# Two layer norms and a rounding move to ScalarE, the feed-forward's low half to VectorE

## The chip, the core and the metric

The kernel runs on one core of one Trainium2 chip. The metric is the device time of one execution in microseconds. The profile is one execution taken by the hardware profiler on that core. In its rows PE is TensorE (matmul), PEld its weight loads, DVE VectorE, ACT ScalarE, POOL GpSimd and SP the engine that issues the transfers. L466 is line 466 of the kernel before.

## The reference

A decoder layer with three sublayers over 8 sequences of 256 tokens and 512 features, each followed by a residual and a layer norm. The weights are made ternary first, which is a setup of its own.

```python
# 1 mixer: h = rmsnorm(x); every bitlinear rounds its input to 8 bits with a scale per token
xp = bitlinear(rmsnorm(x, norm_w), input_proj_w)          # 512 -> 1024
xc = depthwise_conv1d(xp, conv_w, conv_b, 2)
dt = clip(softplus(bitlinear(xc, dt_proj_w)), .001, 1)    # 1024 -> 1024
b_t, c_t = clip(bitlinear(xc, x_proj_w), -5, 5)           # 1024 -> 2 x 1024
alpha = exp(clip(dt * A, -10, 0)); prefix = cumprod(alpha)
hseq = prefix * cumsum(dt * b_t / prefix_shift)
x = layernorm(x + x + bitlinear(silu(hseq * tanh(c_t)), out_proj_w))
# 2 weighted average over time (wkv), with x as the keys and the context as the values
x = layernorm(x + wkv(time_decay, time_first, x, ctx))
# 3 feed-forward, ternary weights, its output rounded to 4 bits with one scale for all
x = layernorm(x + fp4(ternary(gelu(ternary(x, W1) + b1), W2) + b2))
```

## The kernel before, in words

Each engine has an instruction stream of its own, written out by hand; semaphores named in the code order them (`wait(eng, signal, b, k)` waits until the k-th increment for batch b). An engine runs its stream strictly in order, so an instruction that waits holds up everything behind it. After a setup (the weights are loaded, summed, made ternary) and a prologue, a body is run ten times less one: body b, 1 to 9, does several batches at once, each in another stage. It has the products, the recurrence and the scans of batch b+1, the projection and convolution of b+2, the mixer's output, norm and keys of b, and the second norm and the feed-forward of b-1. `at(step, b, ...)` leaves a step out where its batch does not exist, so bodies 1 to 5 are full and 6 to 9 get emptier. Then a last pass does the third norm.

The steps that matter here, with the lines of the kernel before:

- `x_quantised` (L934 to L946, VectorE): from the largest absolute value of each token a scale (four small instructions), then the rounding of batch b+2 in two passes of 512 columns and one of 1024.
- `mixer_out` on VectorE adds the residual and takes the statistics (L1081, L1084). `mixer_rsqrt` on GpSimd makes the reciprocal root of the variance (L464 adds the epsilon, L466 is the power). `mixer_norm` on VectorE (L1102) applies it: two passes of 512 columns. TensorE's and ScalarE's `keys` follow.
- `mixed`, `mixed_rsqrt` and `mixed_norm` (L1132, L464/L466, L1138) are the same for the second norm. From its output TensorE transposes, ScalarE makes the half `hi` in `x2_high` (L693), VectorE the rest in `x2_low` (L1144), and the feed-forward starts.
- The feed-forward goes in 8 quarters-of-a-quarter q, two blocks of 256 hidden columns each. `hidden(q)` on TensorE (L1498); `gelu(q)` on ScalarE (L704), which then scales `h` in place (L712) and casts it to `hh` in half precision (L714); `hidden_low(q)` on GpSimd (L459) makes `hl = h - hh`; `output(q)` on TensorE (L1510) needs both. TensorE's `output(q)` stands behind `hidden(q + 2)`, and ScalarE's scaling of q waits for `output(q - 2)`, which frees the buffer.
- `conv_scales` on VectorE (L974) reduces what TensorE has transposed in `conv_tokens` (L1393), and `conv_rounded` on ScalarE (L602) uses it.
- `y_rounded` (L665, ScalarE) rounds the mixer's y, with a scale from VectorE's `y_scales` (L1071 to L1076). `alpha` (L641) is an exponential whose table has to be loaded before it.

## Time and profile before

| what | value |
|---|---|
| median of 3 runs | 1047.35 us (1045.24 to 1050.54) |
| the profiled execution | 1044.89 us, its span 1043.1 us |
| busy in the span: VectorE | 806.0 us, 77%, 1274 instructions |
| ScalarE | 669.8 us, 64%, 929 instructions |
| TensorE matmul / weight load | 628.5 us, 60% / 468.9 us, 45% |
| GpSimd | 148.0 us, 14%, 151 instructions |
| TensorE's mean granted clock | 0.823 |

A busy share is a mean over setup, bodies and last pass, so the table ranks the engines and no more; what a change is worth at one place is read from the timeline of that place. A row of a timeline gives the start and length in microseconds, the engine, the line, what is written from what, and in brackets how long the engine was idle before and which instruction ended that.

### The profile page before, as it was taken

Reading aid. Unit: us, or ns where it says so; the run is one execution under the profiler, and the core shown is the slowest. Engines: PE = TensorE matmul, PEld = TensorE weight load, DVE = VectorE, ACT = ScalarE, POOL = GpSimd, SP = SyncE. Lnnn points to the kernel's source line nnn. Section 1 sums busy time; section 2 is a strip of 40 time slices with the busy share of each in tenths; the row PEclk is TensorE's granted clock in tenths of the full one; section 3 lists DMA queues with packets and bytes.
Section 4 is the critical chain, followed back from the end, with each engine's and each line's share of the span. In section 5 each row is a group of like instructions: output and inputs, shape, how many; then the busy total and the mean of one; then the engine's idle time right before and its main releaser. Section 6 shows DMA issues by size and latency. Waiting matters only on the chain.

```text
span 1043.1 us, 12507 instructions
## 1 busy us (share of the span) xinstructions
PE 628.5 (60%) x4290; PEld 468.9 (45%) x4298; DVE 806.0 (77%) x1274; ACT 669.8 (64%) x929; POOL 148.0 (14%) x151
## 2 busy tenths in 40 slices
PE   0304352152625778967887896888679877686600
PEld 0203242142514665755665565566557644454400
DVE  0834878979887799999989999999899988443155
ACT  7776836368424667957776785877678666474432
POOL 1100000010000103112210311121031023121211
PEclk9956676576865899989998998999899988797955
DMA  8600514001000200020002002000100200205035
GB/s 355 270 0 1 200 62 161 1 0 40 22 0 1 81 1 1 2 101 1 1 27 75 2 0 101 0 0 11 71 0 0 82 0 1 81 1 201 21 128 194
DMA packets 18398, 59.88 MB, mean 57 GB/s; under 512 B 1712, under 2 KB 1712, under 8 KB 15280
## 3 DMA queue, kind: packets, MB, share of 16 engines
q1 hardware_dynamic: 18352, 59.29, 15.3%
q8 instruction: 26, 0.43, 0.2%
q14 instruction: 20, 0.16, 0.0%
HBM read 46.70 MB, written 12.58 MB: 57 GB/s over the span
## 4 chain that ended last, share of the span: by engine, by line
DVE 34%; PE 25%; issue 19%; ACT 17%; POOL 2%; DMA 2%; DVEq 0%; SPq 0%; ACTq 0%; POOLq 0%
PE big L1352 8%; PE pair L1510 5%; PE hid L1498 5%; ACT work L533 3%; DVE work L1046 3%; DVE work L1052 3%; DVE work L994 2%; DVE work L1059 2%; DVE sm L1071 2%; DVE sm L974 1%; PE two L1462 1%; DVE work L882 1%; PE two L1432 1%; DMA work<-y_dram 1%; ACT work L596 1%
## 5 line engine op out<-in xcount | busy, mean ns | idle before, releaser
L1498 PE MATMUL hid<-work,w_late 128*128 128x256 f16 x1024 | 139.6, 296 | 28.4 <-ACT work L704 26.0
L1498 PEld LDWEIGHTS hid<-work,w_late 128*128 128x128 f16 x1024 | 107.2, 106 | 57.0 <-ACT work L704 31.4
L1510 PE MATMUL pair<-w_late,work 128*128 128x512 f16 x512 | 123.3, 387 | 9.0 <-POOL work L459 8.8
L1352 PE MATMUL big<-work,w_x 128*128 128x256 bf16 x1024 | 123.4, 281 | 5.1 <-DVE work L994 5.1
L1352 PEld LDWEIGHTS big<-work,w_x 128*128 128x128 fp8e4 x1024 | 103.4, 101 | 20.2 <-issue 5.6
L459 POOL TENSOR_TENSOR work<-work 128x512 f16<-128x512 f32 x64 | 86.5, 1352 | 166.0 <-ACT work L714 166.0
L994 DVE TENSOR_TENSOR work<-big,work 128x512 f32<-128x512 f32 x96 | 62.6, 682 | 23.0 <-PE big L1352 22.2
L1510 PEld LDWEIGHTS pair<-w_late,work 128*128 128x128 f16 x512 | 50.7, 100 | 62.4 <-POOL work L459 11.4
L704 ACT ACTIVATE work<-hid,pk,sc 128x256 f32<-128x256 f32 x128 | 65.3, 556 | 12.5 <-PE hid L1498 6.4
L712 ACT ACTIVATE work<-work,sc 128x512 f32<-128x512 f32 x64 | 46.2, 723 | 35.8 <-PE pair L1510 33.9
L464 POOL TENSOR_SCALAR sm<-sm 128x2 f32<-128x2 f32 x16 | 7.7, 484 | 428.7 <-DVE sm L1084 428.7
L1352 PE MATMUL big<-work,w_dt 128*128 128x256 bf16 x512 | 65.2, 291 | 5.0 <-issue 4.3
L1352 PE MATMUL big<-work,w_in 128*128 128x256 bf16 x256 | 39.0, 319 | 44.2 <-DVE work L994 30.2
L596 ACT ACTIVATE work<-work,pk 128x256 f32<-128x256 f32 x64 | 37.6, 588 | 37.9 <-DVE work L953 26.3
L1352 PEld LDWEIGHTS big<-work,w_dt 128*128 128x128 fp8e4 x512 | 53.6, 105 | 16.4 <-issue 7.2
L665 ACT ACTIVATE work<-two,rnd,sm 128x1024 f32<-128x1024 f32 x16 | 19.3, 1204 | 59.9 <-DVE sm L1075 59.9
L1352 PEld LDWEIGHTS big<-work,w_in 128*128 128x128 bf16 x256 | 27.8, 113 | 54.9 <-issue 23.5
L1462 PE MATMUL two<-ident,work 128*128 128x128 f32 x128 | 23.3, 342 | 40.8 <-ACT work L665 22.0
L602 ACT ACTIVATE work<-two,rnd,sm 128x1024 f32<-128x1024 f32 x16 | 19.3, 1204 | 42.3 <-DVE sm L978 42.3
L1052 DVE TENSOR_TENSOR_SCAN work<-work 128x256 f32<-128x256 f32 x64 | 45.3, 769 | 0.0
L1000 DVE TENSOR_SCALAR work<-work 128x1024 f32<-128x1024 f32 x48 | 43.8, 913 | 1.7
L1393 PE MATMUL two<-ident,work 128*128 128x128 f32 x128 | 22.5, 332 | 34.9 <-DVE work L967 20.5
(183 smaller groups left out, 1503.0 us busy)
## 6 DMA issues: line engine op xcount, KB each, us to landing
work<-x SPq DMA_DIRECT2D x16, 512.0 KB, 5.4
work<-w SPq DMA_DIRECT2D x8, 1024.0 KB, 4.7
work<-wx SPq DMA_DIRECT2D x7, 1024.0 KB, 23.9
w_late<-wdt SPq DMA_DIRECT2D x4, 1024.0 KB, 13.8
work<-ctxt SPq DMA_DIRECT2D x8, 512.0 KB, 4.1
x_dram<-work SPq DMA_DIRECT2D x8, 512.0 KB, 3.2
y_dram<-work SPq DMA_DIRECT2D x16, 256.0 KB, 2.0
work<-x_dram SPq DMA_DIRECT2D x8, 512.0 KB, 5.8
```

The source lines that it names most:

```text
L459: g.tensor_tensor(hl[:, o], h[:, o], hh[:, o], ALU.subtract).then_inc(hl_done.sem, 1)
L533: s.activation(junk, raw[name][c // 2][:, (c % 2) * CH // 2:(c % 2 + 1) * CH // 2], ACT.Abs, accum_out=part[name][:, c:c + 1]).then_inc(ab ...
L596: s.activation(xc[:, m], xp[:, m, 0:T], ACT.Identity, scale=pcol("cw", TAPS * m), bias=pcol("cb", m)).then_inc(tap0_done.sem, 1)
L704: s.activation(h[:, m % 4], hid[i][:], ACT.Gelu, bias=pcol("b1", m), scale=a1_scale).then_inc(gelu_done.sem, 1)
L712: s.activation(h[:, o:o + 2], h[:, o:o + 2], ACT.Identity, scale=hscale).then_inc(hs2_done.sem, 1)
L994: t.tensor_tensor(dst[:, 2 * k:2 * k + 2], big[use % NB][:], rows_of(area[r], 2), ALU.mult)\
L1000: t.tensor_scalar(s, s, high, low, ALU.min, ALU.max).then_inc((zc_done, bc_done, cc_done)[n].sem, 1)
L1052: t.tensor_tensor_scan(ah[:, m], al[:, m], ah[:, m], initial=0.0, op0=ALU.mult, op1=ALU.max)\
L1352: last = t.matmul(big[use % NB][:, j], w[:, k, n0 + j * P:n0 + (j + 1) * P], rhs[:, k], start=(k == 0), stop=(k == kn - 1))
L1462: last = t.transpose(two[:, m * T + i * P:m * T + (i + 1) * P], x1[:, i, m * P:(m + 1) * P], ident[:])
L1498: last = t.matmul(hid[i][:], w1v[:, k, m * P:(m + 1) * P], part_[:, k], start=(k == 0 and n == 0), stop=(k == KD - 1 and n == 1))
L1510: last = t.matmul(pair[i][:], part_[:, o, i * P:(i + 1) * P], w2v[:, m], start=(m == 0 and n == 0), stop=(m == KH - 1 and n == 1))
```

## The change

Four things change. `mixer_norm`, `mixed_norm` and the two passes of the rounding (now `x_rounded`) become activations on ScalarE with a scale and a bias per token. As ScalarE computes scale times x plus bias, `rsqrt` on GpSimd gets two more small operations: the negated mean and its product with the reciprocal root. `gelu` no longer scales `h` in place: one activation casts scale times `h` directly to `hh`. And `hidden_low` goes from GpSimd to VectorE, as one instruction that scales `h` and subtracts `hh`. The steps get new places in the streams; the four small instructions of `x_quantised` move up in VectorE's.

```diff
                 wait(pool, rst_v, b)
                 g.tensor_tensor(rst, rst, cst[:, 2:4], ALU.pow).then_inc(rst_done.sem, 1)
-            def hidden_low(b, q):
-                wait(pool, hh_done, b, q + 1)
-                o = slice(2 * (q % 2), 2 * (q % 2) + 2)
-                g.tensor_tensor(hl[:, o], h[:, o], hh[:, o], ALU.subtract).then_inc(hl_done.sem, 1)
-            def rsqrt(b, ready, mv, rs, mid, done, eps):
+            def rsqrt(b, ready, mv, rs, nm, mid, done, eps):
                 wait_apart(pool, pool_held, ready, b)
                 g.tensor_scalar(rs, mv[:, :, 1], 1.0, eps, ALU.mult, ALU.add).then_inc(mid.sem, 1)
-                wait(pool, mid, b)
+                g.tensor_scalar(nm, mv[:, :, 0], -1.0, 0.0, ALU.mult, ALU.add).then_inc(mid.sem, 1)
+                wait(pool, mid, b, 1)
                 g.tensor_tensor(rs, rs, cst[:, 2:4], ALU.pow).then_inc(done.sem, 1)
+                wait(pool, mid, b, 2)
+                wait(pool, done, b, 1)
+                g.tensor_tensor(nm, nm, rs, ALU.mult).then_inc(done.sem, 1)
             def mixer_rsqrt(b):
-                rsqrt(b, ag1_done, mv1, rs1, v1_done, rs1_done, EPS / 4)
+                rsqrt(b, ag1_done, mv1, rs1, nm1, v1_done, rs1_done, EPS / 4)
             def mixed_rsqrt(b):
-                rsqrt(b, ag2_done, mv2, rs2, v2_done, rs2_done, EPS)
+                rsqrt(b, ag2_done, mv2, rs2, nm2, v2_done, rs2_done, EPS)
             def prologue():
                 b1_maximum()
...
                 at(mixed_rsqrt, b - 1)
                 at(x_scaled, b + 2)
                 at(mixer_rsqrt, b)
-                at(hidden_low, b - 1, 0)
-                at(hidden_low, b - 1, 1)
-                at(hidden_low, b - 1, 2)
-                at(hidden_low, b - 1, 3)
-                at(hidden_low, b - 1, 4)
-                at(hidden_low, b - 1, 5)
-                at(hidden_low, b - 1, 6)
-                at(hidden_low, b - 1, 7)
             run(pool, prologue, body)
...
                 wait(act, onx_full, b, 2)
                 wait(act, big_read, b - 1, 4)
                 s.activation(area["r1"], two[:, D:D + T], ACT.Identity, scale=ws["in"]).then_inc(r1_done.sem, 1)
+            def x_rounded(b):
+                wait(act, xs_done, b)
+                for i in range(TT):
+                    s.activation(xw[:, i], xw[:, i], ACT.Identity, scale=sr[:, i:i + 1], bias=rnd[:, 0:1]).then_inc(xf_done.sem, 1)
+                wait(act, xf_done, b)
+                wait(act, onx_full, b - 1)
+                s.activation(xi, xw, ACT.Identity, bias=rnd[:, 1:2]).then_inc(xi_done.sem, 1)
+            def mixer_norm(b):
+                wait(act, rs1_done, b)
+                wait(act, x2_out, b - 1)
+                wait(act, w_full, b - 1, 3)
+                for i in range(TT):
+                    s.activation(x1[:, i], xr[:, i], ACT.Identity, scale=rs1[:, i:i + 1], bias=nm1[:, i:i + 1]).then_inc(x1_done.sem, 1)
+            def mixed_norm(b):
+                wait(act, rs2_done, b)
+                for i in range(TT):
+                    s.activation(x1[:, i], x1[:, i], ACT.Identity, scale=rs2[:, i:i + 1], bias=nm2[:, i:i + 1]).then_inc(x2_done.sem, 1)
             def conv_tap(b, half):
...
                 else:
                     wait(act, *((pair_full[1], b - 1) if q else (h_used, b - 1)))
                 o = 2 * (q % 2)
-                s.activation(h[:, o:o + 2], h[:, o:o + 2], ACT.Identity, scale=hscale).then_inc(hs2_done.sem, 1)
-                wait(act, hs2_done, b, q + 1)
-                s.activation(hh[:, o:o + 2], h[:, o:o + 2], ACT.Copy).then_inc(hh_done.sem, 1)
+                s.activation(hh[:, o:o + 2], h[:, o:o + 2], ACT.Identity, scale=hscale).then_inc(hh_done.sem, 1)
             def prologue():
                 constants()
...
                 x_squares(2)
                 alpha(1, 1)
                 y_rounded(0, 0)
+                x_rounded(2)
                 y_rounded(0, 1)
                 y_channels(0, 0)
                 y_channels(0, 1)
...
                 at(x_squares, b + 2)
                 at(softplus_log, b + 1, 0)
                 at(softplus_log, b + 1, 1)
+                at(mixed_norm, b - 1)
                 at(alpha, b + 1, 0)
                 at(y_rounded, b, 0)
                 at(x2_high, b - 1)
                 at(alpha, b + 1, 1)
+                at(x_rounded, b + 2)
                 at(y_rounded, b, 1)
                 at(y_channels, b, 0)
                 at(x_transposed, b + 2)
...
                 at(conv_tap, b + 2, 0)
                 at(conv_tap, b + 2, 1)
                 at(tanh, b + 1)
+                at(mixer_norm, b)
                 at(gelu, b - 1, 1)
                 at(gelu, b - 1, 2)
                 at(keys, b)
...
                 t.reciprocal(sr, rx1).then_inc(xs_done.sem, 1)
                 wait(dve, xs_done, b, 3)
                 t.tensor_tensor(sr, sr, rst, ALU.mult).then_inc(xs_done.sem, 1)
-                wait(dve, xs_done, b, 4)
-                for i in range(TT):
-                    t.tensor_scalar(xw[:, i], xw[:, i], sr[:, i:i + 1], ROUND, ALU.mult, ALU.add).then_inc(xf_done.sem, 1)
-                wait(dve, xf_done, b)
-                wait(dve, onx_full, b - 1)
-                t.tensor_scalar(xi, xw, ROUND, None, ALU.subtract).then_inc(xi_done.sem, 1)
             def projected(b):
...
                         .then_inc(out_read.sem, 1)
                 statistics(b, xr, bn1, mv1, (out_read, 0), st1_done, ag1_done)
-            def mixer_norm(b):
-                wait(dve, rs1_done, b)
-                wait(dve, x2_out, b - 1)
-                wait(dve, w_full, b - 1, 3)
-                for i in range(TT):
-                    t.tensor_scalar(x1[:, i], xr[:, i], mv1[:, i, 0:1], rs1[:, i:i + 1], ALU.subtract, ALU.mult)\
-                        .then_inc(x1_done.sem, 1)
             def wkv_below(b):
                 wait(dve, ekv_done, b)
                 for m in range(KD):
...
                     t.tensor_tensor(x1[:, i], x1[:, i], two[:, i * D:(i + 1) * D], ALU.add).then_inc(t2_done.sem, 1)
                 statistics(b, x1, bn2, mv2, (t2_done, 0), st2_done, ag2_done)
-            def mixed_norm(b):
-                wait(dve, rs2_done, b)
-                for i in range(TT):
-                    t.tensor_scalar(x1[:, i], x1[:, i], mv2[:, i, 0:1], rs2[:, i:i + 1], ALU.subtract, ALU.mult)\
-                        .then_inc(x2_done.sem, 1)
             def x2_low(b):
                 wait(dve, hi_done, b)
                 t.scalar_tensor_tensor(lo, two[:].rearrange("p (c t) -> p c t", c=KD), X_SCALE, hi, ALU.mult, ALU.subtract).then_inc(lo_done.sem, 1)
+            def hidden_low(b, q):
+                wait(dve, hh_done, b, q + 1)
+                o = slice(2 * (q % 2), 2 * (q % 2) + 2)
+                t.scalar_tensor_tensor(hl[:, o], h[:, o], hscale, hh[:, o], ALU.mult, ALU.subtract).then_inc(hl_done.sem, 1)
             def ffn_out(b):
                 for i in range(TT):
...
                 at(product_out, b + 1, B_OUT, 0)
                 at(mixed, b - 1)
                 at(product_out, b + 1, B_OUT, 1)
-                at(mixed_norm, b - 1)
                 at(y_scales, b, 0)
                 at(x_maximum, b + 2)
+                at(x_quantised, b + 2)
                 at(ffn_out, b - 2)
                 at(x2_low, b - 1)
                 at(decay, b + 1, 0)
                 at(dt_b, b + 1, 0)
                 at(y_scales, b, 1)
-                at(x_quantised, b + 2)
                 at(recurrence, b + 1, 0)
                 at(product_out, b + 1, C_OUT, 0)
                 at(decay, b + 1, 1)
...
                 at(recurrence, b + 1, 1)
                 at(largest, b + 1, 0)
                 at(product_out, b + 1, C_OUT, 1)
+                at(hidden_low, b - 1, 0)
                 at(projected, b + 2)
                 at(prefix, b + 1, 0)
                 at(mixer_out, b)
                 at(finite, b + 1, 0)
-                at(mixer_norm, b)
                 at(conv, b + 2, 0)
+                at(hidden_low, b - 1, 1)
                 at(conv, b + 2, 1)
+                at(hidden_low, b - 1, 2)
                 at(largest, b + 1, 1)
                 at(conv_scales, b + 2, 0)
+                at(hidden_low, b - 1, 3)
                 at(values, b)
                 at(prefix, b + 1, 1)
+                at(hidden_low, b - 1, 4)
                 at(conv_scales, b + 2, 1)
                 at(finite, b + 1, 1)
+                at(hidden_low, b - 1, 5)
                 at(wkv_below, b)
+                at(hidden_low, b - 1, 6)
                 at(state, b + 1, 0)
                 at(state, b + 1, 1)
+                at(hidden_low, b - 1, 7)
                 at(wkv_above, b)
                 at(product_out, b + 2, DT_OUT, 0)
                 at(product_out, b + 2, DT_OUT, 1)
```

On ScalarE, in a full body, the stretch from `tanh` to the fourth `gelu`. Before (L647 is `tanh`, L704, L712 and L714 are `gelu`, L679 is `keys`):

```order
L647 ACTIVATE work<-work 128x1024 x2
L704 ACTIVATE work<-hid,pk,sc 128x256 x2
L712 ACTIVATE work<-work,sc 128x512
L714 ACTIVATE work<-work 128x512
L704 ACTIVATE work<-hid,pk,sc 128x256 x2
L712 ACTIVATE work<-work,sc 128x512
L714 ACTIVATE work<-work 128x512
L679 ACT_TABLE_LOAD
L679 ACTIVATE work<-two,sc 128x256 x4
L704 ACT_TABLE_LOAD
L704 ACTIVATE work<-hid,pk,sc 128x256 x2
```

And now (L659 is `tanh`, L593 `mixer_norm`, L716 and L724 are `gelu`, L691 is `keys`):

```order
L659 ACTIVATE work<-work 128x1024 x2
L593 ACTIVATE work<-work,sm 128x512 x2
L716 ACTIVATE work<-hid,pk,sc 128x256 x2
L724 ACTIVATE work<-work,sc 128x512
L716 ACTIVATE work<-hid,pk,sc 128x256 x2
L724 ACTIVATE work<-work,sc 128x512
L691 ACT_TABLE_LOAD
L691 ACTIVATE work<-two,sc 128x256 x4
L716 ACT_TABLE_LOAD
L716 ACTIVATE work<-hid,pk,sc 128x256 x2
```

`mixer_norm` has come between `tanh` and the `gelu` of the second quarter, and every `gelu` has one activation less.

On ScalarE, at the beginning of a full body. Before (L629 is the logarithm, L641 `alpha`, L665 `y_rounded`):

```order
L629 ACT_TABLE_LOAD
L629 ACTIVATE work<-work 128x1024 x2
L641 ACT_TABLE_LOAD
L641 ACTIVATE work<-work,sc 128x256 x4
L665 ACTIVATE work<-two,rnd,sm 128x1024
```

And now (L641 is the logarithm, L598 `mixed_norm`, L653 `alpha`, L677 `y_rounded`):

```order
L641 ACT_TABLE_LOAD
L641 ACTIVATE work<-work 128x1024 x2
L598 ACTIVATE work<-work,sm 128x512 x2
L653 ACT_TABLE_LOAD
L653 ACTIVATE work<-work,sc 128x256 x4
L677 ACTIVATE work<-two,rnd,sm 128x1024
```

`mixed_norm` has come between the logarithm and the table load of `alpha`.

On VectorE, around `conv_scales`, in the second half of a full body. Before (L1052 is `largest`, L974 to L978 `conv_scales`, L1031 `values`, L1059 `prefix`, L1065 `finite`):

```order
L1052 SCALAR_TENSOR_TENSOR work<-work 128x256 x4
L974 TENSOR_REDUCE sm<-two 128x1
L976 TENSOR_SCALAR sm<-sm 128x1
L978 RECIPROCAL sm<-sm 128x1
L1031 TENSOR_TENSOR work<-work 128x1024
L1059 SCALAR_TENSOR_TENSOR work<-work,cst 128x256 x4
L974 TENSOR_REDUCE sm<-two 128x1
L976 TENSOR_SCALAR sm<-sm 128x1
L978 RECIPROCAL sm<-sm 128x1
L1065 SCALAR_TENSOR_TENSOR work<-work 128x1024
```

And now (L1063 is `largest`, L985 to L989 `conv_scales`, L1147 `hidden_low`, L1042 `values`, L1070 `prefix`, L1076 `finite`):

```order
L1063 SCALAR_TENSOR_TENSOR work<-work 128x256 x4
L985 TENSOR_REDUCE sm<-two 128x1
L987 TENSOR_SCALAR sm<-sm 128x1
L989 RECIPROCAL sm<-sm 128x1
L1147 SCALAR_TENSOR_TENSOR work<-work,sc 128x512
L1042 TENSOR_TENSOR work<-work 128x1024
L1070 SCALAR_TENSOR_TENSOR work<-work,cst 128x256 x4
L1147 SCALAR_TENSOR_TENSOR work<-work,sc 128x512
L985 TENSOR_REDUCE sm<-two 128x1
L987 TENSOR_SCALAR sm<-sm 128x1
L989 RECIPROCAL sm<-sm 128x1
L1076 SCALAR_TENSOR_TENSOR work<-work 128x1024
```

Two `hidden_low` stand between the two `conv_scales`; a third follows `finite`, and in the same way two more come later.

## Rows read from the trace of the kernel before

**Rows 1.** Windows, two bodies: us, busy us (instructions) by engine, clock, DMA share, GB/s.
```profile
529.99:621.83 91.84, 74.13 (x538) 56.24 (x537) 86.05 (x138) 67.75 (x98) 16.81 (x15) 0.93 0.08 30
807.55:877.50 69.95, 55.20 (x379) 38.55 (x377) 63.24 (x96) 47.15 (x66) 14.87 (x12) 0.93 0.09 31
```

**Rows 2.** Timeline of VectorE, 575 to 609 us: start, length, instruction, idle before.
```profile
575.59 1.19 DVE L1065 SCALAR_TENSOR_TENSOR work<-work 128x1024 f32<-128x1024 f32 x1
577.83 1.63 DVE L1102 TENSOR_SCALAR work<-work,sm 128x512 f32<-128x512 f32 x2 [1.04 <-POOL sm L466]
...
593.68 1.23 DVE L974 TENSOR_REDUCE sm<-two 128x1 f32<-128x1024 f32 x1 [0.28 <-PE two L1393]
...
606.30 1.21 DVE L1021 TENSOR_TENSOR work<-work 128x1024 f32<-128x1024 f32 x1
...
608.68 2.18 DVE L1021 TENSOR_TENSOR work<-work 128x1024 f32<-128x1024 f32 x1
```

**Rows 3.** Timeline of ScalarE, 575 to 600 us.
```profile
576.86 1.00 ACT L704 ACTIVATE work<-hid,pk,sc 128x256 f32<-128x256 f32 x2
...
582.82 0.73 ACT L712 ACTIVATE work<-work,sc 128x512 f32<-128x512 f32 x1 [2.02 <-PE pair L1510]
583.58 0.63 ACT L714 ACTIVATE work<-work 128x512 f16<-128x512 f32 x1
...
588.41 1.02 ACT L704 ACTIVATE work<-hid,pk,sc 128x256 f32<-128x256 f32 x2
```

**Rows 4.** Timeline of GpSimd, 570 to 635 us.
```profile
575.87 0.96 POOL L464 TENSOR_SCALAR sm<-sm 128x2 f32<-128x2 f32 x1 [34.51 <-DVE sm L1084]
576.92 0.69 POOL L466 TENSOR_TENSOR sm<-sm,cst 128x2 f32<-128x2 f32 x1
...
628.36 0.19 POOL L464 TENSOR_SCALAR sm<-sm 128x2 f32<-128x2 f32 x1 [18.58 <-DVE sm L1084]
```

**Rows 5.** Timeline of VectorE, 635 to 650 us.
```profile
638.63 1.23 DVE L1144 SCALAR_TENSOR_TENSOR work<-two,work 128x1024 f16<-128x1024 f32 x1
...
643.62 0.15 DVE L934 TENSOR_TENSOR sm<-sm 128x2 f32<-128x2 f32 x1
...
645.93 2.43 DVE L1046 TENSOR_TENSOR_SCAN work<-work 128x256 f32<-128x256 f32 x4
```

**Rows 6.** Timeline of ScalarE, 625 to 645 us.
```profile
627.68 1.28 ACT L641 ACT_TABLE_LOAD   x1
628.98 1.70 ACT L641 ACTIVATE work<-work,sc 128x256 f32<-128x256 f32 x4
634.65 1.20 ACT L665 ACTIVATE work<-two,rnd,sm 128x1024 f32<-128x1024 f32 x1 [3.97 <-DVE sm L1075]
...
643.62 1.20 ACT L665 ACTIVATE work<-two,rnd,sm 128x1024 f32<-128x1024 f32 x1 [3.44 <-DVE sm L1075]
```

**Rows 7.** Lines of VectorE, whole run: count, busy us, mean ns, idle before.
```profile
L1093 DVE SCALAR_TENSOR_TENSOR work<-two,sm,work 128x512 f32<-128x512 f32 x16 | 11.2, 737 | 9.3 <-PE two L1455 9.3
...
L943 DVE TENSOR_SCALAR work<-work,sm 128x512 f32<-128x512 f32 x16 | 7.1, 484 | 0.3
...
L946 DVE TENSOR_SCALAR work<-work 128x1024 bf16<-128x1024 f32 x8 | 5.5, 694 | 0.3
```

**Rows 8.** Timeline of ScalarE in bodies 6 and 7, 838 to 922 us.
```profile
840.01 1.00 ACT L704 ACTIVATE work<-hid,pk,sc 128x256 f32<-128x256 f32 x2
...
847.34 1.02 ACT L704 ACTIVATE work<-hid,pk,sc 128x256 f32<-128x256 f32 x2 [4.90 <-POOL work L459]
...
856.57 1.02 ACT L704 ACTIVATE work<-hid,pk,sc 128x256 f32<-128x256 f32 x2
...
919.25 1.02 ACT L704 ACTIVATE work<-hid,pk,sc 128x256 f32<-128x256 f32 x2
```

**Rows 9.** Timeline of VectorE in body 7, 905 to 915 us.
```profile
910.53 2.66 DVE L1102 TENSOR_SCALAR work<-work,sm 128x512 f32<-128x512 f32 x2 [1.20 <-POOL sm L466]
```

**Rows 10.** Timeline of ScalarE in the setup, 260 to 275 us.
```profile
269.34 1.20 ACT L665 ACTIVATE work<-two,rnd,sm 128x1024 f32<-128x1024 f32 x1 [2.83 <-DVE sm L1075]
```

13 lines of the change are left out of this document (8 added, 5 removed).

## The prediction

> **What bounds the kernel now.** I read the page's engine shares, then one body of the loop in a window, then the timelines of VectorE, ScalarE and GpSimd in that body. Bodies 1 to 5 are full ones; the window of one [rows 1] shows VectorE busy 86.05 us of 91.84, TensorE 74.13, ScalarE 67.75, GpSimd 16.81. By that view alone VectorE is the limit and whatever it is spared is won. The timeline says otherwise at one place. At 593.68 VectorE starts `conv_scales(b+2, 0)` after a wait of only 0.28 for TensorE's transposes [rows 2]: its queue and another chain arrive there almost together. The other chain is the feed-forward's, over ScalarE and TensorE [rows 3]: `gelu(b-1, 1)` at 576.86, the scaling of `gelu(b-1, 2)` at 582.82 (it waited 2.02 for TensorE's `output`), its copy at 583.58, `keys` with two table loads, `gelu(b-1, 3)` at 588.41, and 5.3 us later the reduction at 593.68. A lighter VectorE gains there only what this chain gains.
>
> The third reading is GpSimd's. The same two-column `L464` took 0.96 at 575.87 and 0.19 at 628.36 [rows 4]; the slow one lay beside VectorE's `L1065` (575.59 to 576.78) and ended with it. The other way round, VectorE's `L1021` took 1.21 alone and 2.18 at 608.68 [rows 2], where a low half ran on GpSimd. So the two engines hold each other up, about 0.97 a block.
>
> **The change, part by part.** Times are those of the bodies shown; the profiled execution took 1044.89 us (span 1043.1).
>
> First half of a body. Two things leave VectorE: `mixed_norm`, and the passes of `x_quantised`, whose whole block ran from 643.62 to 645.93, 2.31 us [rows 5]. But `x2_low` at 638.63 [rows 5] cannot come earlier. It waits for ScalarE, where `y_rounded(b, 0)` started at 634.65 after 3.97 idle [rows 6]. In the change `mixed_norm(b-1)` stands in that queue ahead of the table load (1.28) and `alpha` (1.70). GpSimd's part starts at 628.36; 0.19, then 0.69 for the power [rows 4], the two new small operations and some 0.3 of hand-overs follow. The trace has neither of the two: the nearest rows are 0.19 and 0.69, so 0.4 to 1.4 for both, and I take 0.6, since a negation is like the 0.19 and a product lies between. That gives 630.1. Two activations of 512 columns at 0.73 [rows 3] give 631.6, load and `alpha` 634.6: `y_rounded` starts where it did, only now the wait that hid there is used up (ends 0.3 early, 0.8 late). `alpha`, `y_rounded` and, through TensorE, `x2_low` are queued behind `mixed_norm`; one more microsecond would show in full. `x_rounded(b+2)` costs ScalarE 2 x 0.73 + 1.20 = 2.7 and lies in the idle 3.44 before `y_rounded(b, 1)` at 643.62 [rows 6]. So the gain is the 2.31 behind `y_scales(b, 1)`. The first `hidden_low` takes back 11.2 / 16 = 0.70 by the nearest form, `L1093` [rows 7], partly where VectorE would wait for TensorE's `projected`. I take 2.0 gained at the mixer's statistics; ends 1.6 and 2.3.
>
> The hand-over. Behind `mixer_norm(b)`, on ScalarE now, is queued `gelu(b-1, 1)`, and for that wait TensorE's `hidden(2)` and VectorE's second `hidden_low`. Before, `gelu` at 576.86 did not depend on the norm at all. Now: statistics done at 575.59 - 2.0 = 573.6; GpSimd's two operations ended 2.0 later (577.61) [rows 4], the new two add 0.6, so 576.2; two activations and a hand-over 1.6, so `gelu` starts at 577.8, 0.9 later than before. Of the copies that vanish only the one at 583.58 (0.63) lay in this chain [rows 3]; the others lay in waits for TensorE. Net, the reduction at 593.68 comes 0.3 later (ends 0.5 earlier, from the cheap operations, and 1.4 later). VectorE, spared `L1102` with its wait (1.63 + 1.04 [rows 2]) and three blocks by GpSimd, reaches it some 6 us earlier and waits: that is where its savings go.
>
> Second half. From that reduction to the end of the body VectorE's queue is the limit again. It gets five of the eight `hidden_low`, 5 x 0.70 = 3.5, and loses two blocks by GpSimd, 2 x 0.97 = 1.9 [rows 2]: 1.6 longer; I take 1.5, as such instructions overlap a little (ends 1.0 and 2.5, with one block only). A full body: 0.3 + 1.5 = 1.8 longer, five bodies 9 (ends 2 and 20).
>
> Bodies 6 and 7. Body 6 took 69.95 [rows 1]. There is no `conv_tap` there to keep ScalarE busy, so `gelu(5, 1)` ran at 840.01 [rows 8]; `gelu(5, 2)` waited 4.90, to 847.34, for a low half that stood behind `mixer_rsqrt(6)` on GpSimd, whose end was therefore near 846.1. In the change that low half is out of the way, but `gelu(5, 1)` itself stands behind `mixer_norm(6)`: 846.1, plus 2.0 because `alpha` is now late (no idle to cover `mixed_norm` here), plus 0.7 for `hidden_low` and 0.6 for the new operations, plus 1.6, is 851.0. From `gelu` 1 to `gelu` 3 a body takes 588.41 - 576.86 = 11.55, less the copy 10.9 [rows 3]: 861.9 against 856.57 [rows 8], 5.3 late. VectorE meanwhile stands at `hidden_low(5, 1)` to `(5, 3)`, with `largest`, `values` and `prefix` queued behind: about 1.7 more. I take 7 (ends 4 and 9). Body 7: `mixer_norm(7)` began at 910.53 [rows 9]; 911.1 with the new operations, `gelu(6, 1)` at 912.7, `gelu(6, 3)` at 923.6 against 919.25 [rows 8], 4.4 late, of which the shorter end gives back some 0.8: 3.6 (ends 2.5 and 5). Body 8: the norm about 1 later, the last low half about 1 shorter: 0.
>
> Setup. `x_quantised(2)` stands behind `y_scales(0, 1)`, whose end started `y_rounded(0, 1)` at 269.34 [rows 10]. The change puts `x_rounded(2)` ahead of that `y_rounded`: four small steps, 0.7, and 2.7 on ScalarE, 3.4 late, with TensorE's `y_channels` and products behind it. The passes of batch 1 leave VectorE's queue, 2 x 7.1 / 16 + 5.5 / 8 = 1.6 [rows 7]; `mixer_norm(0)` gives about 1; `x_rounded(0)` behind the casts of a weight costs between 0 and 2.7, I take 0.8. Together 1.6 longer (ends -1 and 4).
>
> Sum: 9 + 7 + 3.6 + 1.6 = 21, so 1044.89 + 21 = 1066. The median of the three runs before, 1047.35, lies 2.5 above the profiled one; I say **1067**.
>
> The Trainium skill, SBUF — State Buffer, Who interferes with whom, says that GpSimd shares a port pair with VectorE as an exclusive lock, against a VectorE instruction with two SBUF inputs too. The rows on `L464` and `L1021` agree. By that rule GpSimd's small operations, which before found VectorE waiting for them, would meet `conv` back to back, all of them with two such inputs: that is the third rival.
>
> **The rivals.** Faster: VectorE is the limit after all. Spared a body: 1.6 (passes), 2.7 (`L1102` and its wait), about 0.9 (`mixed_norm`), five blocks 4.8; added 8 x 0.70 = 5.6; 4.4 less, five bodies 22. With 8 of the 12 from setup and tail left the time is 1031. It decides at `conv_scales(b+2, 0)`: the transposes would have to come 4 us earlier than now. For it speaks the 86.05 of 91.84, against it the 0.28. The Trainium skill, Perfetto Trace Analysis, Identifying the Most-Contended Engine, would have the busiest engine relieved first, which is this rival.
>
> The change does little: the new operations take 0.4 and the statistics come 2.3 earlier, so a full body is even to 1 us longer, and VectorE does not stall in body 6. Some 6 in all, 1051.
>
> Much slower: each of GpSimd's four operations in front of `mixer_norm` waits for a VectorE instruction as the 0.96 did: 4 x 0.96 + 0.3 = 4.1 instead of 2.6, 1.5 more a body, 7.5 in all, 1074.
>
> **How the numbers follow.** The forecast 0.58 (1057 to 1072), faster 0.12, little 0.14, much slower 0.16. About 0.5%, 5 us, is what a measurement of this kernel can tell from no change; of the third case somewhat over half lies inside it. So faster 0.12, same 0.08, slower 0.80. The range leaves out the faster rival and the top of the last: 1046 to 1082.
>
> **What would show it.** The reduction of `conv_scales(b+2, 0)` with a wait of several microseconds on TensorE instead of 0.28; ScalarE's `mixer_norm` ending a wait on GpSimd, and `gelu(b-1, 1)` right behind it; in body 6 VectorE waiting for ScalarE at `hidden_low`; bodies 1 to 5 of 93 to 94 us; `y_rounded(0, 1)` over 3 us later against `y_scales`. I am wrong if full bodies get shorter than 91: then the feed-forward's chain moved with VectorE, either because the norm reached ScalarE before `tanh` ended, or because `keys` and its loads had slack that I did not see.

## The result and the profile after

The changed kernel takes 1076.03 us (median of 4 runs, 1074.55 to 1077.74) against 1046.48 for the kernel before on the same chip (4 runs, 1045.24 to 1050.54): a ratio of 1.0276, 95% interval 1.0243 to 1.0309. It is slower, as forecast, by 29.6 us where the forecast had 20. Its profiled span is 1074.7, 31.6 above the one before. Lines are now those of the changed kernel: `mixer_norm` L593, `mixed_norm` L598, `gelu` L716 and its cast L724 on ScalarE; `hidden_low` L1147, `conv_scales` L985, the recurrence L1057 on VectorE; `rsqrt` L459 to L465 on GpSimd; `hidden` L1506, `output` L1518 on TensorE. A body is cut where VectorE starts `average` (L1036 before, L1047 after), so body 3 is 530.0 to 621.8 before and 540.0 to 635.9 after, and "at 49.4" means 49.4 us behind that start. The q of the feed-forward are eight pieces of 256 hidden columns each.

The windows of bodies 3 and 6 (columns as in [rows 1]):

```profile
540.00:635.93 95.93, 75.28 (x538) 56.69 (x537) 80.86 (x140) 68.53 (x97) 7.49 (x11) 0.91 0.08 28
826.81:905.50 78.69, 57.17 (x379) 40.92 (x377) 60.71 (x100) 49.01 (x64) 3.53 (x8) 0.85 0.08 27
```

VectorE is 5.2 us less busy in body 3 and the body is 4.1 longer; before [rows 1] it was busy 94% of it, now 84%. ScalarE has hardly more to do. So the time went into waiting, and the timelines of body 3 show where. GpSimd first, in front of `mixer_norm`:

```profile
584.90 0.96 POOL L459 TENSOR_SCALAR sm<-sm 128x2 f32<-128x2 f32 x1 [33.23 <-DVE sm L1095]
585.95 0.32 POOL L460 TENSOR_SCALAR sm<-sm 128x2 f32<-128x2 f32 x1
586.23 0.93 POOL L462 TENSOR_TENSOR sm<-sm,cst 128x2 f32<-128x2 f32 x1
587.30 0.55 POOL L465 TENSOR_TENSOR sm<-sm 128x2 f32<-128x2 f32 x1
```

Four operations instead of the two of [rows 4], 2.95 us from first start to last end instead of 1.74. ScalarE waits for them:

```profile
584.00 1.99 ACT L659 ACTIVATE work<-work 128x1024 f32<-128x1024 f32 x2
588.02 1.52 ACT L593 ACTIVATE work<-work,sm 128x512 f32<-128x512 f32 x2 [2.03 <-POOL sm L465]
589.44 1.00 ACT L716 ACTIVATE work<-hid,pk,sc 128x256 f32<-128x256 f32 x2
...
592.05 0.56 ACT L716 ACTIVATE work<-hid,pk,sc 128x256 f32<-128x256 f32 x1 [0.86 <-DVE work L1147]
593.68 0.56 ACT L716 ACTIVATE work<-hid,pk,sc 128x256 f32<-128x256 f32 x1 [1.06 <-PE hid L1506]
596.26 0.72 ACT L724 ACTIVATE work<-work,sc 128x512 f16<-128x512 f32 x1 [2.02 <-PE pair L1518]
597.00 1.28 ACT L691 ACT_TABLE_LOAD   x1
```

`tanh` (L659) ends at 585.99, and before, `gelu(b-1, 1)` followed it at once [rows 3]; now it waits 2.03 and then stands behind the norm. It starts at 49.4 instead of 46.9. TensorE, whose `hidden(2)` needs it, in the same stretch:

```profile
590.04 3.60 PE L1506 MATMUL hid<-work,w_late 128*128 128x256 f16 x16 [6.04 <-ACT work L716]
593.43 2.79 PE L1518 MATMUL pair<-w_late,work 128*128 128x512 f16 x8
596.06 1.04 PE L1470 MATMUL two<-ident,work 128*128 128x128 f32 x8
596.93 1.91 PE L1506 MATMUL hid<-work,w_late 128*128 128x256 f16 x16
```

The same 16 matmuls take 3.60 here and 1.91 at 596.93. In the idle of 6.04 TensorE's clock fell to the lower of its two levels (1.2 GHz): the granted clock is 0.50 from 588.5 to 595.2, and 1.00 (2.4 GHz) behind that. VectorE in the same body (L1005 is `product_out`, L964 `projected`, L1076 `finite`) stands at the end of this chain, at `conv_scales(b+2, 0)`:

```profile
561.96 2.43 DVE L1057 TENSOR_TENSOR_SCAN work<-work 128x256 f32<-128x256 f32 x4
...
574.14 0.69 DVE L1005 TENSOR_TENSOR work<-big,work 128x512 f32<-128x512 f32 x1 [0.72 <-PE big L1360]
...
577.97 0.69 DVE L964 TENSOR_TENSOR work<-big,work 128x512 f32<-128x512 f32 x1 [0.55 <-PE big L1360]
...
584.62 1.19 DVE L1076 SCALAR_TENSOR_TENSOR work<-work 128x1024 f32<-128x1024 f32 x1
...
606.45 1.23 DVE L985 TENSOR_REDUCE sm<-two 128x1 f32<-128x1024 f32 x1 [6.33 <-PE two L1401]
```

The wait of 0.28 [rows 2] has become 6.33, and the reduction comes at 66.45 instead of 63.68. In body 6 ScalarE waits longer still:

```profile
869.85 1.52 ACT L593 ACTIVATE work<-work,sm 128x512 f32<-128x512 f32 x2 [7.20 <-POOL sm L465]
871.27 1.00 ACT L716 ACTIVATE work<-hid,pk,sc 128x256 f32<-128x256 f32 x2
...
882.11 1.02 ACT L716 ACTIVATE work<-hid,pk,sc 128x256 f32<-128x256 f32 x2
```

VectorE in the same body, at the second and third `hidden_low`:

```profile
873.05 0.75 DVE L1147 SCALAR_TENSOR_TENSOR work<-work,sc 128x512 f16<-128x512 f32 x1 [4.56 <-ACT work L724]
877.95 0.75 DVE L1147 SCALAR_TENSOR_TENSOR work<-work,sc 128x512 f16<-128x512 f32 x1 [4.14 <-ACT work L724]
```

`gelu(5, 1)` comes at 44.5 in its body instead of 32.5 [rows 8], and VectorE waits for it at the low halves.

By stages, from where the bodies start: setup +2.6 (348.94 against 346.37), bodies 1 to 5 +16.7 (477.87 against 461.18), body 6 +8.7, body 7 +4.6, the rest -1.0: 31.6.

### The profile page after: what moved, and what is told of

Its sections match the earlier page's. It is cut to its first block, busy times and chain, and to the rows that moved or that the text cites. A ratio compares the mean times of both kernels' runs of the same rounds, so it can differ in the third digit from the quotient of the medians.

```text
span 1074.7 us, 12473 instructions
## 1 busy us (share of the span) xinstructions
PE 642.1 (60%) x4290; PEld 477.0 (44%) x4298; DVE 774.6 (72%) x1282; ACT 678.1 (63%) x921; POOL 70.0 (7%) x119
## 4 chain that ended last, share of the span: by engine, by line
DVE 29%; PE 25%; issue 21%; ACT 19%; POOL 3%; DMA 2%; DVEq 0%; SPq 0%; ACTq 0%; POOLq 0%
PE big L1360 8%; PE hid L1506 5%; PE pair L1518 4%; ACT work L524 3%; DVE work L1070 2%; DVE work L1005 2%; DVE work L1147 2%; DVE sm L985 2%; DVE work L1057 2%; ACT work L653 1%; PE two L1440 1%; DVE work L1063 1%; PE two L1470 1%; ACT L653 1%; ACT work L677 1%
## 5 line engine op out<-in xcount | busy, mean ns | idle before, releaser
L1506 PE MATMUL hid<-work,w_late 128*128 128x256 f16 x1024 | 145.4, 304 | 55.2 <-ACT work L716 52.8
L1506 PEld LDWEIGHTS hid<-work,w_late 128*128 128x128 f16 x1024 | 110.2, 109 | 86.2 <-ACT work L716 58.2
L1518 PE MATMUL pair<-w_late,work 128*128 128x512 f16 x512 | 126.8, 396 | 6.5 <-DVE work L1147 6.5
L1147 DVE SCALAR_TENSOR_TENSOR work<-work,sc 128x512 f16<-128x512 f32 x64 | 47.7, 746 | 73.8 <-ACT work L724 73.8
L1005 DVE TENSOR_TENSOR work<-big,work 128x512 f32<-128x512 f32 x96 | 62.7, 682 | 30.8 <-PE big L1360 30.0
L716 ACT ACTIVATE work<-hid,pk,sc 128x256 f32<-128x256 f32 x128 | 67.9, 560 | 23.3 <-PE hid L1506 18.7
L1518 PEld LDWEIGHTS pair<-w_late,work 128*128 128x128 f16 x512 | 51.7, 102 | 63.0 <-DVE work L1147 9.2
L724 ACT ACTIVATE work<-work,sc 128x512 f16<-128x512 f32 x64 | 46.2, 722 | 47.1 <-PE pair L1518 45.5
L1360 PE MATMUL big<-work,w_dt 128*128 128x256 bf16 x512 | 68.4, 300 | 7.9 <-issue 5.3
L985 DVE TENSOR_REDUCE sm<-two 128x1 f32<-128x1024 f32 x16 | 19.6, 1222 | 58.2 <-PE two L1401 58.2
L1360 PE MATMUL big<-work,w_in 128*128 128x256 bf16 x256 | 35.5, 299 | 30.9 <-DVE work L1005 18.2
L459 POOL TENSOR_SCALAR sm<-sm 128x2 f32<-128x2 f32 x16 | 7.7, 483 | 668.6 <-DVE sm L1095 668.6
L614 ACT ACTIVATE work<-two,rnd,sm 128x1024 f32<-128x1024 f32 x16 | 19.3, 1203 | 48.2 <-DVE sm L989 48.2
L535 ACT ACTIVATE work<-work,rnd,sc 128x2048 f32<-128x2048 f32 x19 | 38.8, 2083 | 4.2 <-DVE w_late L904 4.2
L1470 PEld LDWEIGHTS two<-ident,work 128*128 128x128 f32 x128 | 20.2, 183 | 45.9 <-issue 15.0
```

Of the source, the lines that this page charges most:

```text
L535: s.activation(dst, src, ACT.Identity, scale=inv[name], bias=rnd[:, 0:1]).then_inc(magic_done.sem, 1)
L716: s.activation(h[:, m % 4], hid[i][:], ACT.Gelu, bias=pcol("b1", m), scale=a1_scale).then_inc(gelu_done.sem, 1)
L724: s.activation(hh[:, o:o + 2], h[:, o:o + 2], ACT.Identity, scale=hscale).then_inc(hh_done.sem, 1)
L985: t.tensor_reduce(m, two[:], axis=AX.X, op=ALU.max, apply_absolute_value=True).then_inc(m2_done.sem, 1)
L1005: t.tensor_tensor(dst[:, 2 * k:2 * k + 2], big[use % NB][:], rows_of(area[r], 2), ALU.mult)\
L1147: t.scalar_tensor_tensor(hl[:, o], h[:, o], hscale, hh[:, o], ALU.mult, ALU.subtract).then_inc(hl_done.sem, 1)
```

## Experiments

The profiles' landmarks in one table: lengths of the bodies, and in bodies 1 to 5 where `gelu(b-1, 1)` starts, how long it is from there to `keys` on ScalarE (the table load L691), where `conv_scales(b+2, 0)` starts, and from there to the body's end. All in us. The bodies of e3 are as long as those of the changed kernel, the bodies of e7 as those of e1; e8 and e12 are told where they come.

| kernel | bodies 1 to 5 | 6, 7 | gelu 1 at | gelu 1 to keys | conv_scales at | to the end |
|---|---|---|---|---|---|---|
| before | 91.8 91.8 91.8 92.1 93.6 | 70.0, 62.7 | 46.6 to 47.2 | 7.4 7.4 7.4 5.7 6.0 | 63.7 to 65.2 | 28.1 to 28.5 |
| after | 95.6 95.5 95.9 95.4 95.5 | 78.7, 67.3 | 48.8 to 49.4 | 7.6 to 7.8 | 66.0 to 66.5 | 29.4 to 29.5 |
| e1 | 89.4 88.5 90.9 89.7 89.8 | 71.7, 58.8 | 44.3 to 45.3 | 5.1 5.1 6.7 5.0 5.0 | 59.1 to 61.4 | 29.4 to 29.5 |
| e2 | 89.1 89.4 90.9 89.5 89.6 | 74.2, 60.9 | 45.2 to 45.5 | 5.2 5.2 6.7 5.4 5.4 | 59.7 to 61.4 | 29.4 to 29.5 |
| e4 | 95.2 95.6 95.8 95.6 95.6 | 77.1, 66.8 | 48.7 to 49.2 | 7.6 to 7.8 | 65.8 to 66.3 | 29.4 to 29.5 |
| e5 | 92.8 92.2 92.6 92.4 92.4 | 68.2, 61.1 | 47.0 to 47.6 | 5.0 to 5.1 | 62.8 to 63.4 | 29.4 to 29.5 |
| e6 | 92.5 94.3 92.8 92.8 94.2 | 77.1, 65.5 | 47.5 to 48.2 | 7.1 to 8.9 | 64.5 to 66.2 | 28.1 |
| e9 | 95.8 95.7 95.9 95.7 95.7 | 80.1, 66.0 | 49.8 to 50.0 | 6.7 to 7.3 | 66.2 to 66.4 | 29.4 to 29.5 |
| e10 | 95.3 95.4 95.8 95.6 95.6 | 80.5, 66.2 | 48.9 to 49.2 | 7.5 to 7.8 | 65.9 to 66.3 | 29.4 to 29.5 |
| e11 | 92.4 92.7 92.8 91.9 91.9 | 79.9, 65.9 | 48.0 to 48.9 | 5.0 to 5.1 | 62.4 to 63.4 | 29.4 to 29.5 |

**e1: `mixer_norm` back on VectorE.** GpSimd's negation and product for it go too.

```diff
 # ScalarE
...
-                at(mixer_norm, b)
                 at(gelu, b - 1, 1)
 # VectorE
...
                 at(finite, b + 1, 0)
+                at(mixer_norm, b)
                 at(conv, b + 2, 0)
...
```

> The changed kernel with mixer_norm alone back on VectorE, behind finite(b+1, 0) as before, and GpSimd's two extra operations for it gone. Theory of the hand-over: in the changed kernel gelu(b-1, 1) started 2.6 us later than before in a body (589.44 from a body start of 540.00, against 576.86 from 530.00), since it stands behind the norm, and 0.9 more was lost up to keys because TensorE came out of a 6.0 us idle at a low granted clock (0.60). Both should vanish: gelu(b-1, 1) has no wait on GpSimd, full bodies fall from 95.6 to about 92.2, body 6 from 78.7 to about 73, body 7 from 67.3 to about 63.5, and the kernel takes about 1050. Rival, the low halves on VectorE (each holds up TensorE's output and through it the next gelu): the bodies stay above 94 and the kernel above 1068.

Measured 1030.36 (1029.54 to 1034.67; 0.9858 of before, 0.9826 to 0.9890). Not only is the loss gone: this is 1.4% faster than the kernel before, some 15 us. I had expected 1050, as I gave gelu only its old place back; but `tanh` had moved up too, so that gelu comes 1.4 to 2.7 earlier than before, and in four of the five bodies the stretch to `keys` takes 5.0 to 5.1, where the kernel before took 5.7 to 7.4.

**e2: one line moved.** Everything of the change stays, ScalarE's norm and GpSimd's four operations too.

```diff
-                at(mixer_norm, b)
                 at(gelu, b - 1, 1)
+                at(mixer_norm, b)
                 at(gelu, b - 1, 2)
```

> The changed kernel with one line of ScalarE's order moved: mixer_norm(b) behind gelu(b-1, 1) instead of ahead of it; everything else stays, the four GpSimd operations too. Theory of the hand-over (it is the place in the queue, not the engine or the added work): gelu(b-1, 1) starts about 2.5 us earlier in a full body, the norm lies in the 2.0 us in which gelu(b-1, 2) waits for TensorE's output, full bodies about 92; in body 6 the norm still waits for GpSimd, now ahead of gelu(5, 2), so that only about 2.5 of its 8.7 come back, in body 7 about 2.5: in all about 1054. Rival, the cost lies in GpSimd's added operations and in VectorE's low halves, which stay: full bodies 94.5 or more, 1068 or more.

Measured 1034.61 (1032.54 to 1034.96; 0.9878 of before, 0.9853 to 0.9904). The place of one step in ScalarE's queue is worth 41 us; 22 were expected. The timeline of ScalarE in body 4 (from 616.83):

```profile
662.07 1.00 ACT L716 ACTIVATE work<-hid,pk,sc 128x256 f32<-128x256 f32 x2
663.10 0.72 ACT L724 ACTIVATE work<-work,sc 128x512 f16<-128x512 f32 x1
664.18 1.52 ACT L593 ACTIVATE work<-work,sm 128x512 f32<-128x512 f32 x2 [0.36 <-POOL sm L465]
665.61 1.00 ACT L716 ACTIVATE work<-hid,pk,sc 128x256 f32<-128x256 f32 x2
```

GpSimd is as slow as in the changed kernel, but gelu's 1.7 us now lie over it and the norm waits only 0.36. Against the changed kernel a full body is some 5.9 shorter: 3.7 by the start of gelu and 2.1 between gelu and `keys`. The second part was in no sum at this size, and e11 is about it.

**e3: the setup.**

```diff
-                x_rounded(2)
                 y_rounded(0, 1)
+                x_rounded(2)
```

> The changed kernel with one line of ScalarE's setup moved: x_rounded(2) behind y_rounded(0, 1) instead of ahead of it. Theory of the setup term: y_rounded(0, 1) starts 3.3 us earlier against the end of y_scales, of which x_rounded(2) takes back 0.7 ahead of y_channels(0, 0); the first body starts about 2.6 earlier (346.3 instead of 348.9), all bodies keep their lengths, about 1073.4. Rival: what bounds the setup is x_transposed(2) and TensorE's products behind it, which need x_rounded(2): then the first body starts within 0.5 of 348.9 and the time stays at 1076.

Measured 1072.93 (1071.74 to 1073.99; 1.0254 of before, 1.0228 to 1.0281): 3.1 less than the changed kernel by the medians, but the two intervals overlap, so that the trace has to show it. `y_rounded(0, 1)` starts at 268.42, before `x_rounded(2)`, where it stood at 272.11 behind it. The first body starts at 344.08, 4.9 earlier, of which some is not this edit: kernels with the same setup started it between 347.4 and 349.4. The bodies keep their lengths.

**e4: `mixed_norm` back on VectorE,** ahead of `y_scales(b, 0)`, with GpSimd's two operations for it gone.

```diff
 # ScalarE
...
-                at(mixed_norm, b - 1)
                 at(alpha, b + 1, 0)
 # VectorE
...
                 at(product_out, b + 1, B_OUT, 1)
+                at(mixed_norm, b - 1)
                 at(y_scales, b, 0)
...
```

> The changed kernel with mixed_norm alone back on VectorE, ahead of y_scales(b, 0) as before, and GpSimd's two extra operations for it gone. Theory of the covered norm: in a full body it only used up ScalarE's idle ahead of y_rounded (15.0 us of idle are left at that line instead of 59.9 over the kernel), and y_rounded, x2_high and x2_low stood where they did before; so bodies 1 to 5 stay within 0.4 of 95.6, body 6 gets 2.0 to 3 shorter and body 7 1 to 2 shorter, about 1072 in all. Rival: the norm's chain over GpSimd to x2_low costs every body, about 1.5 each: full bodies 94.1, about 1063.

Measured 1072.71 (1071.59 to 1073.85; 1.0249 of before, 1.0223 to 1.0275). Bodies 1 to 5 stay as they were (95.2 to 95.8), 6 and 7 are 1.6 and 0.5 shorter: the norm did lie in idle time, except where a body has none.

**e5 and e6: the two halves of the change alone.** e5 is the kernel before with `hidden_low` on VectorE and the direct cast; e6 is the changed kernel without these two.

```diff
 # e5, against the kernel before: ScalarE's gelu, and hidden_low from GpSimd's body to VectorE's
-                s.activation(h[:, o:o + 2], h[:, o:o + 2], ACT.Identity, scale=hscale).then_inc(hs2_done.sem, 1)
-                wait(act, hs2_done, b, q + 1)
-                s.activation(hh[:, o:o + 2], h[:, o:o + 2], ACT.Copy).then_inc(hh_done.sem, 1)
+                s.activation(hh[:, o:o + 2], h[:, o:o + 2], ACT.Identity, scale=hscale).then_inc(hh_done.sem, 1)
...
```

> The kernel before with the feed-forward's part of the change alone: hidden_low on VectorE at the changed kernel's places, the high half by one activation; norms and roundings stay on VectorE. Theory (the gain of the two runs with mixer_norm out of gelu's way comes from ScalarE's and VectorE's first half running earlier, so from the roundings and mixed_norm moved, and from the copy saved): here only the copy is saved at the hand-over, conv_scales(b+2, 0) comes 0 to 0.6 earlier than before, and the second half is 1.3 longer for five low halves, as in the changed kernel; full bodies 92.5 to 93.2, body 6 about 70, body 7 about 58.5, in all about 1047. Rival: the feed-forward's part pays by itself (GpSimd no longer holds up VectorE, the copies are gone): full bodies below 90.5, about 1032.

> The changed kernel with the feed-forward's part undone: low halves on GpSimd and the scaling and copy of the high half as before; norms and roundings on ScalarE as in the changed kernel, mixer_norm ahead of gelu(b-1, 1). Theory of the hand-over: the norm in gelu's way costs by itself; against the changed kernel's 95.6 a full body is 1.3 shorter in the second half and 0.6 longer for the copy, about 94.8, bodies 6 and 7 together some 10 us longer than before, in all about 1070. Rival (the low halves on VectorE made the slowdown): full bodies below 92, below 1048.

e5 measured 1040.68 (9 runs, 1037.67 to 1044.22; 0.9941 of before, 0.9924 to 0.9958), e6 1064.27 (1063.01 to 1065.21; 1.0170, 1.0146 to 1.0193). The theory nearly held in e5's bodies (92.2 to 92.8, where 92.5 to 93.2 were expected), not in its sum, where setup and last pass were 5 us shorter. e6 went the way that was expected, but its full bodies took 93.3 in the mean where the theory had 94.8. The halves give -6 and +17, the change +30: they are not independent. In e5 the stretch from gelu to `keys` is down to 5.0, and this pays for most of the 1.3 more behind `conv_scales`; with the norm in gelu's way it is at 7.7 again, and the 1.3 remain.

**e7 and e8: versions that beat both.** e7 is e1 and e3 together; e8 has `mixed_norm` on VectorE besides.

> The version that the first four runs point to: mixer_norm on VectorE as before, and x_rounded(2) behind y_rounded(0, 1) in the setup; mixed_norm, the roundings and the feed-forward's part as in the changed kernel. The first edit alone measured 1030.4, the second took 3.1 off the changed kernel's time; if the two add, as they lie in different stretches, 1027. Rival: the setup's gain is lost where the first body starts, since other transfers or chains meet there: 1030.

> The version with mixer_norm on VectorE and x_rounded(2) behind y_rounded(0, 1), which measured 1026.7, with mixed_norm on VectorE too: of the three moves to ScalarE only the roundings stay, with the feed-forward's part. By the run that moved mixed_norm alone, body 6 gets 1.5 and body 7 0.5 shorter; VectorE gets 1.0 more in the first half of a full body, where it waits for TensorE and ScalarE about as long, and is within 0.7 of being the limit at conv_scales in bodies 4 and 5: 1024 to 1027. Rival: VectorE is the limit throughout once gelu is free, and 1.0 a body shows: 1030.

e7 measured 1026.70 (1026.40 to 1028.41; 0.9812 of before, 0.9788 to 0.9836), e8 1028.32 (1028.24 to 1029.09; 0.9822, 0.9797 to 0.9847). The two edits of e7 add up. e8 lies above the 1024 to 1027 that I expected: body 6 is 2.0 shorter than in e7, but bodies 2, 4 and 5 are 1.4 to 2.5 longer. In these three `hidden(2)` took 2.35 to 3.24 and the stretch from gelu to `keys` 6.7 to 6.8 at a granted clock of 0.75, in bodies 1 and 3 1.92 and 5.0 to 5.1 at 1.00. In the three `gelu` itself came 0.4 to 1.3 later, so that more of the loss is TensorE's clock than the norm on VectorE; which of the two kernels is faster these runs do not decide.

**e9 and e10: GpSimd's chain made longer.** Three negations more, to columns that nobody reads, in `mixer_rsqrt` alone (e9) or in `mixed_rsqrt` alone (e10).

```diff
...
                 g.tensor_scalar(rs, mv[:, :, 1], 1.0, eps, ALU.mult, ALU.add).then_inc(mid.sem, 1)
+                for n in range(3 if mv is mv1 else 0):
+                    g.tensor_scalar(sm[:, 68 + 2 * n:70 + 2 * n], mv[:, :, 0], -1.0, 0.0, ALU.mult, ALU.add)
                 g.tensor_scalar(nm, mv[:, :, 0], -1.0, 0.0, ALU.mult, ALU.add).then_inc(mid.sem, 1)
```

> The changed kernel with a suspected cost made larger: three more negations of two columns on GpSimd in mixer_rsqrt alone, written to columns that nobody reads. Theory: mixer_norm, gelu(b-1, 1), keys and conv_scales stand behind GpSimd's chain one to one; three negations beside VectorE's work take 0.3 each by the one that is there (0.32), so mixer_norm, gelu and conv_scales come 0.9 later in every full body and in bodies 6 and 7, about +6.5, 1082. Rival of the predicted list, each of GpSimd's operations waits for a VectorE instruction (0.96): 2.9 a body, about 1096. Rival that GpSimd's chain has slack and only ScalarE's order matters: no change, 1076.

> The changed kernel with three more negations of two columns on GpSimd in mixed_rsqrt alone, written to columns that nobody reads. Theory of the prediction, one more microsecond ahead of mixed_norm shows in full: mixed_norm, alpha, y_rounded(b, 0), x2_low and the recurrence come 0.8 to 0.9 later, and with them the mixer's statistics and the norm in gelu's way; TensorE's idle keeps its length, so its clock gives nothing back; full bodies 96.4, about 1081. Rival: from the recurrence on the first half waits for TensorE's products anyway (VectorE waits 0.72 at product_out and 0.55 at projected), so the statistics come 0 to 0.3 later and the time stays within 2 of 1076.

e9 measured 1076.92 (1076.32 to 1079.10), e10 1076.63 (1075.63 to 1077.73): no change from the changed kernel, against my theory in both: the numbers are those of the rivals. GpSimd in body 4, e9's mixer (L461 are the three, L462 the one that is used):

```profile
682.08 1.11 POOL L461 TENSOR_SCALAR sm<-sm 128x2 f32<-128x2 f32 x3
683.15 0.43 POOL L462 TENSOR_SCALAR sm<-sm 128x2 f32<-128x2 f32 x1
```

The same in e10, for the mixed norm:

```profile
640.79 0.50 POOL L461 TENSOR_SCALAR sm<-sm 128x2 f32<-128x2 f32 x3
641.25 0.19 POOL L462 TENSOR_SCALAR sm<-sm 128x2 f32<-128x2 f32 x1
641.41 0.89 POOL L464 TENSOR_TENSOR sm<-sm,cst 128x2 f32<-128x2 f32 x1
642.45 0.20 POOL L467 TENSOR_TENSOR sm<-sm 128x2 f32<-128x2 f32 x1
```

In e10 the three cost only 0.33 (`mixed_norm` at 8.68 instead of 8.35 in body 4, gelu at 49.16 instead of 48.82), too little to tell the theories apart. The rows say why: the power behind them took 0.89 instead of 0.69, but the last product 0.20 instead of 0.54. In e9 the three cost gelu 1.2 (50.02 instead of 48.82), so that ScalarE does stand behind GpSimd's chain; but from gelu to `keys` the body took 6.8 instead of 7.7. What GpSimd lost, TensorE gave back:

```profile
686.76:693.56 6.80, 6.20 (x33) 4.15 (x34) 4.98 (x10) 3.58 (x8) 0.00 (x0) 0.69 0.00 0
```

The granted clock in that window is 0.69; in the changed kernel's body 4 it is 0.61 (next fence). So the rival's number, no change, came without the slack that it assumed. A wait in front of TensorE and its clock afterwards are not two costs that simply add.

**e11 and e12: TensorE kept busy.** Matmuls that compute nothing of use, ahead of `hidden(2)` in bodies 1 to 5: 40 in the changed kernel (e11), 16 in the kernel before (e12).

```diff
...
+            def keep_busy(b):
+                wait(pe, big_read, b, 4)
+                pe.sem_inc(pe_held.sem, 1)
+                for n in range(40):
+                    t.matmul(big[0][:, 0], w1v[:, 0, 0:P], hi[:, 0], start=True, stop=True)
...
                 at(ffn, b - 1, 1)
+                at(keep_busy, b + 2)
                 at(ffn, b - 1, 2)
```

> The changed kernel with 40 matmuls more on TensorE in each of bodies 1 to 5, ahead of hidden(2), into a PSUM tile that nobody reads: they do nothing but fill the 6.0 us in which TensorE waits for gelu(b-1, 1). Theory of the clock: after that idle the granted clock was 0.60 to 0.62 from gelu(b-1, 1) to keys and that stretch took 7.6 to 7.8; in the version with the norm on VectorE, after an idle of 2.5, it was 1.00 and 5.0 to 5.1 in four bodies of five. Kept busy, TensorE runs hidden(2) in about 1.9 instead of 3.6, the stretch falls to about 5.3 though the norm stays in gelu's way, conv_scales comes 2.4 earlier and full bodies take 93.2: about 1064. Rival, the stretch is long because of VectorE's low half between gelu(b-1, 1) and the output: it stays at 7.6, 1076 or more, since the added matmuls can only be in the way.

> The kernel before, with 16 matmuls more on TensorE in each of bodies 1 to 5, in the 2.5 us ahead of hidden(2), into a PSUM tile that nobody reads. It asks which chain ended at conv_scales(b+2, 0) in the kernel before. TensorE's granted clock was 0.77 from gelu(b-1, 1) to keys in bodies 1 to 3; kept busy it should be 1.00, and that stretch 5.7 to 5.9 instead of 7.4, as it was in bodies 4 and 5. Theory of the prediction (VectorE's queue and the feed-forward's chain arrive there 0.28 apart): VectorE is now the limit, conv_scales comes at most 0.3 earlier, a body gains at most 0.3, in all within 1.5 of 1046.6. Rival, the feed-forward's chain alone set the body: bodies 1 to 3 are 1.5 shorter, 1042.

e11 measured 1059.96 (1059.05 to 1061.48; 1.0125 of before, 1.0098 to 1.0153): 16 us back from the changed kernel by work that does nothing. The windows from gelu to `keys` in bodies 3 and 4 of the changed kernel (the clock is the third column from the end):

```profile
589.44:597.00 7.56, 6.96 (x33) 4.44 (x34) 5.94 (x11) 3.57 (x7) 0.00 (x0) 0.62 0.01 2
684.75:692.44 7.69, 7.09 (x33) 4.44 (x34) 5.94 (x11) 3.57 (x8) 0.00 (x0) 0.61 0.00 0
```

The window of e11 in body 3:

```profile
582.42:587.45 5.03, 4.43 (x33) 3.34 (x34) 4.05 (x9) 3.57 (x8) 0.00 (x0) 1.00 0.00 0
```

TensorE ahead of it in e11, the 40 matmuls and `hidden(2)`:

```profile
576.82 4.53 PE L1530 MATMUL big<-work,w_late 128*128 128x256 f16 x40
583.02 1.92 PE L1506 MATMUL hid<-work,w_late 128*128 128x256 f16 x16 [1.67 <-ACT work L716]
```

The norm still stands in gelu's way (gelu at 48.0 to 48.9), but `hidden(2)` takes 1.92 instead of 3.60, the stretch 5.0 instead of 7.7, and full bodies are 2.8 to 3.6 shorter, 3.2 in the mean: 2.7 in this stretch, and 0.6 because gelu itself comes earlier.

e12 measured 1047.17 (10 runs, 1044.71 to 1049.36; 1.0005 of before, 0.9991 to 1.0019): no change, as the prediction's theory had it. Its window in body 3:

```profile
577.52:583.22 5.70, 5.09 (x39) 3.94 (x40) 4.73 (x8) 4.62 (x10) 2.96 (x3) 1.00 0.00 1
```

And the one of the kernel before:

```profile
576.86:584.23 7.37, 6.77 (x39) 4.59 (x40) 6.37 (x11) 4.73 (x10) 2.96 (x3) 0.77 0.01 3
```

Here the feed-forward's chain got 1.7 shorter at the same place and nothing came of it. VectorE had been only 0.28 ahead, and now comes later itself. In body 3 of e12:

```profile
590.72 4.31 DVE L1052 TENSOR_TENSOR_SCAN work<-work 128x256 f32<-128x256 f32 x4
594.96 1.19 DVE L974 TENSOR_REDUCE sm<-two 128x1 f32<-128x1024 f32 x1
```

Its scan (`largest`, L1052) took 4.31 there and 3.34 in the kernel before, as two low halves on GpSimd, now earlier, lie over it (at 589.98 and 593.15), and the reduction follows without a wait. In bodies 1 and 2 the clock fell later instead: `hidden(4)` took 3.17 and 2.84 instead of 1.92.

## Why the prediction was right, and where it missed

The direction was right, and so was the mechanism in the main: `gelu(b-1, 1)` behind `mixer_norm`, the norm behind GpSimd, VectorE's savings turned into a wait at `conv_scales`. The size was a third too small, most of it in the full bodies: 16.7 instead of 9, with bodies of 95.4 to 95.9 where 93 to 94 were forecast. The time lies inside the stated range but above the 1057 to 1072 of the case that had the largest chance. (The sum of 21 on the median of 1047.35 gives 1068, not 1067.) The prediction read body 3 and took it for all five full ones. In body 4 of the kernel before VectorE came to `conv_scales` without a wait, 2.4 after TensorE's transposes had ended, and in body 5 it came 2.7 after them:

```profile
685.82 1.19 DVE L974 TENSOR_REDUCE sm<-two 128x1 f32<-128x1024 f32 x1
```

By steps:

- *What bounds the kernel.* Right for body 3, from which it was read, and for bodies 1 and 2, where VectorE waited 0.23. In bodies 4 and 5 VectorE itself was the limit there, as the "faster" rival had it for all. That the two chains lie close together e12 and e5 bear out: e12 shortens one of them and gains nothing, and in e5, where `keys` comes 2.2 earlier in body 3, `conv_scales` gains only 0.6.
- *First half, term 0 for the covered norm.* Right: `y_rounded(b, 0)` at 12.78 in its body, before 12.82 (634.65 less 621.83 [rows 6]), its idle used up; e4 confirms it. That one more microsecond there would show in full is open: e10 added only 0.33.
- *First half, 2.0 gained at the mixer's statistics.* Too much. The recurrence came 1.8 to 2.5 earlier, but the statistics 1.0 in body 3, 1.0 to 1.5 in bodies 1 to 4 and 2.6 in body 5 alone: VectorE then met TensorE's products earlier than these were ready (0.72 and 0.55 in the rows above, before only 0.36) and had the first `hidden_low` to do. Missing in body 3: 1.0.
- *GpSimd's two new operations, 0.6.* From the statistics to the norm it is 3.2 to 3.3 instead of 2.0 to 2.2, so 1.2: inside the bounds, mis-sized by 0.6. The Trainium skill (SBUF — State Buffer, Who interferes with whom) has a VectorE instruction with two SBUF inputs contend with GpSimd's reads. The trace agrees in part: beside VectorE's L1076 the first operation took 0.96 (0.19 when free, L464 in [rows 4]) and the power 0.93 instead of 0.69, the negation only 0.32; the third rival had put 0.96 on each. In body 6, where VectorE waits, the last three took 0.19, 0.69 and 0.19.
- *gelu to keys, minus 0.63.* **This is the step whose mechanism was wrong.** It took the stretch of 7.4 [rows 3] as fixed work and subtracted a copy. It is not fixed: it was 5.7 and 6.0 in bodies 4 and 5 of the kernel before, at a clock of 1.00, and 7.4 in bodies 1 to 3 at 0.77. With the longer wait in front of TensorE it became 7.6 to 7.8 in every body, at 0.60 to 0.62: in body 3 0.8 more than forecast, in the mean of five 1.6. e11 fills the idle and leaves the rest, and the stretch falls by 2.7. The Trainium skill (TensorE: Matmul & The Clock Gate, Loop structure matters more than you think) says that TensorE goes cold when a long DMA wait stands between its matmuls; here the wait is for ScalarE, and apart from that the trace agrees: 6.04 idle and then 3.60 for what takes 1.92. The two different lengths of that stretch could have been read in the trace of before.
- *The reduction at conv_scales, +0.3.* It came 2.8 later in body 3, which is 0.3 and the three misses, 1.0, 0.6 and 0.8. By size the first two weigh twice as much there as the clock. In bodies 1 and 2 it came 2.5 and 2.3 later; in 4 and 5 only 2.0 and 0.9, since before it had stood behind VectorE; 2.1 in the mean.
- *Second half, +1.5.* Right in size, 1.3 in bodies 1 to 4 and 1.0 in body 5: 29.4 against 28.1 in every kernel that has the low halves on VectorE, 28.1 in e6, which has not.
- *Bodies 6 and 7, 7 and 3.6.* Measured 8.7 and 4.6, inside their bounds; in body 6 `gelu(5, 1)` came 12.0 later where the prediction had 11.0.
- *Setup 1.6, rest 0.* Measured 2.6 and -1.0. `y_rounded(0, 1)` starts 3.3 behind the end of `y_scales(0, 1)` instead of at it, as worked out; in e3 it starts there again.

Of the rivals, "much slower" has the number, 1074, but not by its mechanism: GpSimd's four operations ended 3.2 behind the statistics (584.62 to 587.85), where it had 4.1 and the forecast 2.6. "Faster", that VectorE is the limit after all, is not this kernel, but it is the kernel one line away: the prediction asked for transposes 4 us earlier, in e2 `conv_scales` comes 2.2 to 5.1 earlier, and the time is 1034.6 where the rival had 1031. So the Trainium skill's advice to optimize the busiest engine first (Perfetto Trace Analysis, Identifying the Most-Contended Engine) pays here, once nothing that the relief adds stands in the queue ahead of the chain that arrives with it.

## What to carry to other kernels

When work moves to a less busy engine, ask what stands behind it in that engine's queue, and put a step that waits behind the step on which others wait: the same instructions were worth +2.8% ahead of one gelu and -1.2% behind it. A stretch with matmuls in it has no fixed length; look for the same stretch in all bodies, and if it has two lengths, read the granted clock and the idle before it. Where two chains meet within a fraction of a microsecond, shortening one gains next to nothing, as e12 shows; and a place read in one repetition of a loop has to be read in the others too, as here another chain came last in two bodies of five.

## What the runs showed of the hardware

TensorE's clock is part of a dependency chain. `hidden(2)`, 16 matmuls of 256 columns, took 3.2 to 3.6 after idles of 4.3 to 10 us, 1.92 after idles of 0.6 to 1.9, and after 2.5 either (1.92 in bodies 1, 2, 4 and 5 of e1, 2.47 in body 3; 3.51, 3.19 and 2.74 in bodies 1 to 3 of the kernel before). The idle right in front does not settle it: `hidden(4)` took 3.17 and 2.84 in bodies 1 and 2 of e12 after 1.95, and 1.92 in body 3 after 1.89. A longer idle need not cost more: e9's was 7.2 instead of 6.0, its `hidden(2)` as long, and its `output` 2.0 instead of 2.9 in body 4, so that the clock had come back earlier.

What an operation of two columns costs on GpSimd depends on what VectorE does beside it. The same three negations of e9 took 1.11 in its full bodies, where VectorE's `conv` runs beside them, and 0.50 in bodies 6 and 7, where VectorE waits. Of body 6:

```profile
870.02 0.50 POOL L461 TENSOR_SCALAR sm<-sm 128x2 f32<-128x2 f32 x3
```

It goes the other way too: in the kernel before VectorE's scan L1052 took 2.4 without a low half on GpSimd beside it, 3.34 with one and 4.31 with two.
